# The block of a mixture-of-experts kernel opened without GpSimd's drain of its transfer queue

**Trace summary.** The page is one execution under the profiler, slowest core; times in us unless marked ns, Lnnn a source line. Parts: engine busy times, 40 slices in busy tenths (PEclk is TensorE's granted clock), DMA queues, the critical chain, the costliest instruction groups (busy, mean ns, idle before and its releaser), DMA issues.

```text
span 159.6 us, 3279 instructions
## 1 busy us (share of the span) xinstructions
PE 122.9 (77%) x874; PEld 108.8 (68%) x874; DVE 105.4 (66%) x401; ACT 78.2 (49%) x203; POOL 101.0 (63%) x111
## 2 busy tenths in 40 slices
PE   4996596996796559999877999999999998710000
PEld 1432485995795459999866999999999998610000
DVE  1796767799477360765789975949949489458500
ACT  4574654777469112344435847747567465400000
POOL 1068889999949990005647777777778244577630
PEclk9999779999779556999999999999999999965555
DMA  4973247775590999993313333333342110383610
GB/s 151 371 310 88 77 119 240 215 239 186 138 308 0 170 206 216 223 211 83 109 59 98 103 103 101 89 112 91 106 96 101 63 38 9 104 276 103 241 66 0
DMA packets 9968, 22.42 MB, mean 141 GB/s; under 512 B 2046, under 2 KB 5374, under 8 KB 9952
## 3 DMA queue, kind: packets, MB, share of 16 engines
q0 software_dynamic: 4848, 15.31, 36.5%
q1 hardware_dynamic: 4400, 6.36, 11.9%
q10 hardware_dynamic: 704, 0.55, 1.1%
HBM read 18.02 MB, written 5.11 MB: 145 GB/s over the span
## 4 chain that ended last, share of the span: by engine, by line
PE 49%; POOL 25%; DVE 8%; DMA 7%; issue 5%; DVEq 1%; POOLq 1%; ACT 1%; ACTq 0%
POOL hn L352 5%; PE up L1227 5%; POOL xt L336 4%; PE up L1231 4%; PE up L1228 4%; POOL rstd L341 4%; POOL we_lo L366 4%; PE up L1125 3%; POOL ws_lo L366 3%; PE up L1127 3%; PE up L1131 3%; DMA w_raw<-result_rows 3%; DMA result_rows<-hm,result_row 2%; PE logits L1213 2%; PE acc L1146 2%
## 5 line engine op out<-in xcount | busy, mean ns | idle before, releaser
L383 POOL DMA_INDIRECT hn<-rows,source_row x23 | 22.8, 989 | 21.7 <-DVE source_row L815 15.3
L389 POOL DMA_INDIRECT result_rows<-hm,result_row x18 | 18.5, 1026 | 9.5 <-ACT hm L573 5.1
L1227 PE MATMUL up<-we_hi,ht_hi 128*128 x46 | 15.4, 336 | 0.0
L1228 PE MATMUL up<-we_lo,ht_hi 128*128 x46 | 14.8, 323 | 0.0
L1000 PE MATMUL acc<-ones_b 128*128 128x512 bf16 x39 | 13.8, 511 | 1.1 <-POOL power L332 1.1
L939 DVE TENSOR_TENSOR w_raw<-up,sg_a 128x176 f32<-128x176 f32 x23 | 7.8, 337 | 10.3 <-ACT sg_a L561 10.2
L1125 PE MATMUL up<-h_hi,ws_hi 128*128 128x256 f32 x48 | 13.8, 308 | 0.0
L336 POOL DMA_INDIRECT xt<-x,nat x8 | 8.0, 1006 | 9.1 <-DVE nat L631 7.5
L1127 PE MATMUL up<-h_hi,ws_lo 128*128 128x256 f32 x48 | 13.3, 298 | 0.0
L561 ACT ACTIVATE sg_a<-up 128x176 f32<-128x176 f32 x23 | 7.3, 318 | 10.2 <-PE up L1231 10.2
L1231 PE MATMUL up<-we_hi,ht_lo 128*128 x46 | 11.2, 324 | 0.0
(11 more groups left out here) (209 smaller groups left out, 445.9 us busy)
## 6 DMA issues: line engine op xcount, KB each, us to landing
we_hi<-w_expert POOLq DMA_DIRECT2D x7, 608.0 KB, 4.2
we_lo<-w_expert POOLq DMA_DIRECT2D x6, 608.0 KB, 12.7
w_raw<-result_rows SPq DMA_DIRECT2D x4, 384.0 KB, 4.6
w_raw<-w_expert SPq DMA_DIRECT2D x2, 608.0 KB, 5.5
w_raw<-w_shared SPq DMA_DIRECT2D x3, 384.0 KB, 6.0
hn<-ctx_t SPq DMA_DIRECT2D x4, 256.0 KB, 4.1
rows<-hn SPq DMA_DIRECT2D x4, 256.0 KB, 2.8
hn<-rows,source_row POOLq DMA_INDIRECT x23, 2.9
```

The source lines that it names most:

```text
L383: pool.indirect_dma_start(slot_in[:, i % SLOT_INS, :], None, rows2, bass.IndirectOffsetOnAxis(source_row[:, i:i + 1].bitcast(U32), 0)).the ...
L389: pool.indirect_dma_start(result_rows, bass.IndirectOffsetOnAxis(result_row[:, i:i + 1].bitcast(U32), 0), slot_out[i % SLOT_OUTS], None, b ...
L1227: pe.matmul(dst, rows_hi, w(we_hi, k), start=(k == 0), stop=False)
L1228: pe.matmul(dst, rows_hi, w(we_lo, k), start=False, stop=False)
```

**Old kernel.**

| what | before |
|---|---|
| time, median of three runs | 161.54 us |
| the profiled execution's own time | 161.37 us |
| its span | 159.6 us |
| POOL (GpSimd) busy | 101.0 us (63%) |
| PE (TensorE) busy | 122.9 us (77%) |
| indirect stores to `out` (L395) | 8, mean 993 ns on POOL |
| landing of an `out` store, median | 2.8 us |

**Computes.**

```python
def _L0_xattn_ref(hidden_states, token_ids, Wg, Wu, Wd):
    tid = jnp.clip(token_ids, 0, VOCAB - 1)
    expert_ids = jnp.minimum(tid // tokens_per_expert, E - 1)
    for e in range(E):
        g = jax.nn.silu(jnp.einsum('bsd,fd->bsf', hidden_states, Wg[e]))
        u = jnp.einsum('bsd,fd->bsf', hidden_states, Wu[e])
        y = jnp.einsum('bsf,df->bsd', g * u, Wd[e])
        out = jnp.where((expert_ids == e)[..., None], y, out)
    return out
...
def _L0_ffn_ref(x, gate_w, w1, w2, w3, sw1, sw2, sw3):
    scores = jax.nn.softmax((xt @ gate_w.T).astype(jnp.float32), axis=-1)
    top_w, top_idx = jax.lax.top_k(scores, TOP_K)
    dense_w = jnp.zeros((T, E), x.dtype).at[jnp.arange(T)[:, None], top_idx].add(top_w)
    for e in range(E):
        h = jax.nn.silu(xt @ w1[e].T) * (xt @ w3[e].T)
        y = y + dense_w[:, e:e + 1] * (h @ w2[e].T)
    z = jax.nn.silu(xt @ sw1.T) * (xt @ sw3.T) @ sw2.T
    return (y + z).reshape(B, S, D)
x = x + _L0_xattn_ref(_layernorm(x, axis=-1), itok_BxS_13_99985, ctx_2048, ctx_2048, ctx_2048)
x = x + _L0_ffn_ref(_layernorm(x, axis=-1), ...)
```

**Modification.**

```diff
-        block = ctx.enter_context(nc.Block())
+        block = ctx.enter_context(nc.Block(no_gpsimd_drain=True))
```

**Estimate beforehand.** The prediction took GpSimd's closing drain, ending near 159.3 us while SyncE waits from 154.9, to bound the kernel's end. 161.54 less 4.4 us gave 157.1 us, with 8 in 10 between 156.3 and 158.6.

**After the run.** New time over old: 0.9698, so faster.

The changed kernel takes 156.25 us, the median of six executions (155.46 to 156.94), against 161.49 us before (161.04 to 161.6, six executions). The measured ratio is 0.9698 with a 95% interval of 0.9653 to 0.9743, a gain of 4.2 to 5.6 us; the two medians alone give 0.9676. The profiled execution took 156.94 us and its span is 155.1 us; 1.84 us lie outside the span, against 1.77 us before.

The account below looks back on a forecast made before the run.

Parts of the forecast that it names:

- the gain is what sticks out behind the last landing: At the block's end: GpSimd's drain ends at 159.3 us, SyncE reaches its drain at 154.9, so 4.4 us are won.
- GpSimd would be at the barrier near 153.2 us: At the closing barrier: without its drain GpSimd arrives near 153.2 us, 1.7 us before SyncE.
- nothing is given back earlier: Ahead of the block's end: no work before 151.5 us moves, so no loss there.
- the rival: After the span: the drain's 4.4 us of work moves outside it, time near 161.5 us; chance within 0.3% 0.10.
- the first 3.4 us: GpSimd's drain from 151.5 to 154.9 us: runs beside the landing of the last stores, so not won.
- the term for the rest of the kernel: Everything but the drain's tail: taken as unchanged, so 161.54 less 4.4 us gives 157.1 us.

Follow-up runs that it names:

- the split one: Kernel before plus one more plain GpSimd drain ahead of the eight output stores, behind a wait for all scattered results to have landed; 163.83 us in one execution.

**Why the prediction was right, and where it missed.**

The main cause: GpSimd's drain, on whose end all engines wait at the barrier that closes the block, has 6.2 us of work for the 75 transfers that GpSimd issued, some 83 ns each, and begins it only when GpSimd has prepared the last store, at 153.11 us. SyncE has seen that store land 1.8 us later, so 4.4 us stick out behind all other work. Without the drain they are gone. With the drain alone put back into the changed kernel, the time went from 155.68 to 160.76 us, 0.999 of the kernel before (0.9945 to 1.0035).

**That the drain ends last and the gain is what sticks out behind the last landing: right.** The prediction took 159.3 us, the drain's end, less 154.9, where SyncE has seen all stores land. The trace after shows SyncE's stand at the barrier fall from 4.6 to 0.2 us, and the span from 159.6 to 155.1 us. That GpSimd would be at the barrier near 153.2 us, ahead of SyncE, is not seen: its first event there stands at 154.9 us, beside SyncE's.

**That nothing is given back earlier: right.** GpSimd begins the last store at 152.09 us, against 152.14 before. Both traces are of executions as long as those of the upper group below; TensorE's and VectorE's drains start 0.5 us earlier in the one after, and this does not reach the last store.

**That the drain's work might move out of the profiled span, to be done before the execution counts as ended: the rival fell.** Outside the span lie 1.84 us now and 1.77 us before, so no time for that work shows there.

**How the drain's 7.77 us were read: wrong in one part.** The prediction said that the first 3.4 us ran beside the landing of the last stores. Of those, 1.6 us were a wait for GpSimd itself, which was still preparing stores until 153.11 us; the drain's own work began there, and only 1.8 us of it ran beside the landing. The subtraction came out the same, since it used only the two ends. In the kernel before, and again with the drain put back by hand, its end lies 6.2 us behind the last prepared store. Held back until everything had landed, it took 6.19 us, not 4.4, and the span grew to 161.0 us.

**The size: the term for the rest of the kernel was taken as fixed.** 161.54 less 4.4 gave 157.1 us, with a range from 156.3. The median is 156.25 us, 0.05 us under that edge; the measured ratio, 0.9698, times 161.54 gives 156.7 us. The drain itself gives no such surplus. The executions of the kernel before, of the changed one and of the one with the drain put back fall into two groups by time, and within a kernel the mean granted clock goes with them: 0.927 to 0.941 in the changed kernel's lower group, 0.898 to 0.913 in its upper one. (Between kernels this mean misleads, as it counts the end of the span, where TensorE idles at 0.50 from 150 us: the kernel with the shorter end has the higher mean. An estimate from the traces: 0.928 over 153.5 us, with 4.5 us at 0.50 more, makes 0.916, beside 0.917 and 0.918 in the lower group of the kernel before.) In two traces of the changed kernel the difference arises between 56 and 70 us, where TensorE is granted 0.76 in one and 0.87 in the other. The 19 timed executions of the kernel before, the 10 of the changed one and the 10 with the drain put back by hand, side by side:

| | lower group | upper group |
|---|---|---|
| before | 3, median 159.98 us | 16, median 161.36 us |
| changed | 6, median 155.46 us | 4, median 156.74 us |
| before less changed | 4.5 us | 4.6 us |
| drain put back | 5, median 159.82 us | 5, median 161.53 us |

Within a group the change is worth 4.5 to 4.6 us, close to the 4.4 us forecast, and the drain put back is within 0.2 us of the kernel before. The rest of the median's 5.2 us is the mix: six of ten executions of the changed kernel drew the lower group, three of 19 of the kernel before. The prediction had no term for this mix; where in its range, or how far below it, the median came out was luck. With the drain put back five of ten drew the lower group, so the missing drain is not needed for it. Whether the option shifts these odds in another way stays open: eleven of 20 with it against three of 19 without is uneven, but no run was made to test it.

**What to carry to other kernels.**

GpSimd's drain at a block's end is worth taking away when its end, not its length, lies behind the last landing: of 7.77 us it lay 4.4 us behind in the kernel before, of 8.76 us in the split one 0.2 us. Read it against the moment when the engine issued its last transfer and the moment when the waiting engine saw the last landing. Here SyncE waits for all eight output stores by their semaphore, so the output does not hang on the drain. Estimate what a drain costs from the transfers that the engine has issued since its last one (83 ns each here, for large and small ones alike), less what runs beside the last landing. And compare executions of the same clock group before giving the rest of a difference to the change.

**What was not expected of the hardware.**

- GpSimd's drain has a price for each transfer it issued, long landed or not: 0.04 us for none, 1.78 us for 21, 5.54 us for 67, 6.19 us for 75. The 21, of which 13 are of 608 KB, cost 85 ns each; the other 54, of 114 KB on average, 83 ns. By the program each takes in 128 rows, so a price for each row is not told apart. What it does for each is not seen in the trace; a walk over transfers that nobody has retired stays the author's theory.
- SyncE pays nothing of the kind: its drain took 7 ns after 19 transfers of its own. At this block's end, with one drain to an engine, the drains of the kernel before took 7 ns on SyncE, 153 ns on ScalarE, 526 and 528 ns on VectorE and TensorE, and 7.77 us on GpSimd.
- Two executions of one program were 1.3 us apart behind the 14 us from 56 to 70 us, in which TensorE, busy over 13 us in both, was granted 0.76 of its full clock in one and 0.87 in the other.
